# Query and output projections as three fp32r products of high and low parts, shared value and key weight buffers, row matmuls further behind

## The edit

The nine products (three output blocks, three input blocks) of each query and output projection are each three fp32r matmuls (high x high, low x high, high x low) into the same bank. ScalarE rounds the weights and x to the high part after they have been loaded to raw buffers, VectorE subtracts to get the low part; the turned attention output is rounded and subtracted by VectorE from PSUM. Wo is now loaded and split for each unit, Wq too. To make room, the value weights are loaded into the buffers of the key weights once the keys of the unit are done (the first unit uses other free tiles), the exponential has three buffers in place of four, the squares one in place of two. A background job of layer 1 queries is now one sequence with the closing of the unit below it, so that loads and splits stand ahead of their use. The row matmuls are due three chunks behind the negatives in the woven phase and four in the tail (one in the lead as before), and the maxima are planned to end two to three chunks earlier.

```diff
-E_SLOTS = 4
+E_SLOTS = 3
 SPACING = 2
 BACKLOG = 5
-MAX_SPAN = {"lead": (8, 4), "woven": (12, 7), "tail": (8, 9)}
+MAX_SPAN = {"lead": (8, 4), "woven": (12, 9), "tail": (8, 12)}
+ROWS_BEHIND = {"lead": 1, "woven": 3, "tail": 4}
...
     def project_q(u):
-        def loads():
-            o.note["q_loads", u] = (done["x_in"], tuple(done["xout"]))
-            o.add("q_loads", u)
+        def w_loads():
+            o.add("wq_loads", u)
+
+        def w_split():
+            o.note["wq_split", u] = done["x_in"]
+            o.add("wq_split", u)
+
+        def x_loads():
+            o.note["x_loads", u] = tuple(done["xout"])
+            o.add("x_loads", u)
+
+        def x_split():
+            o.note["x_split", u] = done["x_in"]
+            o.add("x_split", u)
 
         def q_task(m):
             def go():
@@ -163,13 +175,17 @@
                 done["x_in"] = job
                 split(u, m, ("q", u, m))
             return go
-        return [loads, Pause(2 if u == 2 * B - 1 else 1)] + [(NM, q_task(m)) for m in range(NM)]
+        q = [(NM, q_task(m)) for m in range(NM)]
+        if UNITS[u][0] == 0:
+            return [w_loads, x_loads, Pause(1), w_split, x_split, Pause(1)] + q
+        first, second = close(u - B)
+        return [w_loads] + first + [w_split] + second + [x_loads, Pause(2 if u == 2 * B - 1 else 1), x_split, Pause(1)] + q
...
-            o.note["kv_loads", u] = (done["w"], done["ctx"], done["wv"])
+            o.note["kv_loads", u] = max(done["w"], done["ctx"])
             o.add("kv_loads", u)
...
+        def v_loads():
+            o.note["v_loads", u] = done["w"]
+            o.add("v_loads", u)
+        tasks += [v_loads, Pause(2)]
...
-            if rest:
-                urgent.append((now[0] + rest, rows_task))
+            if g < 2:
+                rows_task()
             else:
-                rows_task()
+                urgent.append((now[0] + ROWS_BEHIND[phase(start_of[g])], rows_task))
...
-        tasks = [combine]
+        def w_loads():
+            o.add("wo_loads", u)
+
+        def w_split():
+            o.note["wo_split", u] = done["wo"]
+            o.add("wo_split", u)
+        tasks = [w_split]
         if layer == 0:
-            tasks += [fuse, fuse_exp, fuse_probs, Pause(1), probs_rows]
-        else:
-            tasks.append(Pause(1))
...
-        return tasks
+        return [w_loads] + ([fuse, fuse_exp, fuse_probs] if layer == 0 else []) + [Pause(1)], tasks
...
-        combine, *rest = close(u)
-        combine()
+        o.add("combine", u)
         if layer == 0:
-            add_job(rest + project_q(B + b), due_of(B + b))
+            add_job(project_q(B + b), due_of(B + b))
             if b + 2 < B:
                 add_job(project_q(b + 2), due_of(b + 2))
             if b % PARTS == 1 and b + 3 < B:
@@ -386,7 +412,8 @@
             if b % PARTS == 0 and b + 2 < B:
                 add_job(project_kv(B + b + 2), due_of(B + b + 2), "kv")
         else:
-            add_job(rest, window_of(start_of[place[(u, 0)]] + 16 * PER_GROUP * NG // PER_GROUP) if b + 2 < B else len(windows))
+            first, second = close(u)
+            add_job(first + second, window_of(start_of[place[(u, 0)]] + 16 * PER_GROUP * NG // PER_GROUP) if b + 2 < B else len(windows))
...
-        w_o = [sb(f"w_o{l}", [P, NM, D]) for l in range(2)]
-        w_q = sb("w_q", [P, NM, D])
+        w_o = [sb("w_o_hi", [P, NM, D], F32R), sb("w_o_lo", [P, NM, D], F32R)]
+        w_q = [sb("w_q_hi", [P, NM, D], F32R), sb("w_q_lo", [P, NM, D], F32R)]
+        w_q_raw, w_o_raw = sb("w_q_raw", [P, NM, D]), sb("w_o_raw", [P, NM, D])
         w_text = sb("w_text", [P, NE, D + IP])
         w_ip = sb("w_ip", [P, NE, D])
-        v_text = sb("v_text", [P, NE, D + IP])
-        v_ip = sb("v_ip", [P, NE, D])
-        x_in = sb("x_in", [P, NM, SQ])
+        x_raw = sb("x_raw", [P, NM, SQ])
+        x_in = [sb("x_in_hi", [P, NM, SQ], F32R), sb("x_in_lo", [P, NM, SQ], F32R)]
+        o_t = [sb("o_t_hi", [P, NM, SQ], F32R), sb("o_t_lo", [P, NM, SQ], F32R)]
...
-        squares = sb("squares", [P, 2, E], BF16)
+        squares = sb("squares", [P, E], BF16)
...
+        def v_weights(u):
+            return (first_v_text, first_v_ip) if u == 0 else (w_text, w_ip)
...
+        SPLITS = {"wq_split": ("wq", w_q_raw, w_q, wq_nth), "x_split": ("x", x_raw, x_in, unit_nth), "wo_split": ("wo", w_o_raw, w_o, wo_nth)}
+        LOADED = {"wq": s_wq, "x": s_x, "wo": s_wo}
...
                         if m == 0:
-                            e.wait_ge(s_x, x_loaded(u))
-                            e.wait_ge(s_wq, x_loaded(u))
+                            e.wait_ge(s_lo["wq"], 2 * wq_nth[u] + 2)
+                            e.wait_ge(s_lo["x"], 2 * unit_nth[u] + 2)
                         bank_free("q", u, m)
-                    mm = e.matmul(bank[bank_of["q", u, m]][0:w, 0:SQ], w_q[0:MW[k], k, P * m:P * m + w], x_in[0:MW[k], k, :],
-                                  start=(k == 0), stop=(k == NM - 1))
+                    for i, (wj, xj) in enumerate(((0, 0), (1, 0), (0, 1))):
+                        mm = e.matmul(bank[bank_of["q", u, m]][0:w, 0:SQ], w_q[wj][0:MW[k], k, P * m:P * m + w], x_in[xj][0:MW[k], k, :],
+                                      start=k == 0 and i == 0, stop=k == NM - 1 and i == 2)
...
-                        e.wait_ge(s_wo, 16 * 4 * NM)
+                        e.wait_ge(s_lo["wo"], 2 * wo_nth[u] + 2)
                         bank_free(*key)
-                    mm = e.matmul(bank[bank_of[key]][0:w, 0:SQ], w_o[layer][0:MW[k], k, P * m:P * m + w], o_t[0:MW[k], k, :],
-                                  start=(k == 0), stop=(k == NM - 1))
+                    for i, (wj, oj) in enumerate(((0, 0), (1, 0), (0, 1))):
+                        mm = e.matmul(bank[bank_of[key]][0:w, 0:SQ], w_o[wj][0:MW[k], k, P * m:P * m + w], o_t[oj][0:MW[k], k, :],
+                                      start=k == 0 and i == 0, stop=k == NM - 1 and i == 2)
...
-                        if sq_count >= 2:
-                            e.wait_ge(s_sq, sq_count - 1)
-                        e.activation(squares[:, sq_count % 2, :].rearrange("p (x y) -> p x y", x=2),
+                        if sq_count:
+                            e.wait_ge(s_sq, sq_count)
+                        e.activation(squares.rearrange("p (x y) -> p x y", x=2),
...
+                elif kind in SPLITS:
+                    name, raw, (hi, lo), nth_of = SPLITS[kind]
+                    e.wait_ge(LOADED[name], 16 * NM * (nth_of[s[1]] + 1))
+                    if note[s] >= 0:
+                        e.wait_ge(s_bg, note[s] + 1)
+                    for h, f in zip(rows_of_chunks(hi), rows_of_chunks(raw)):
+                        e.activation(h, f, ACT.Copy).then_inc(s_hi[name], 1)
...
+                elif kind in SPLITS:
+                    name, raw, (hi, lo), nth_of = SPLITS[kind]
+                    for i, (h, f, r) in enumerate(zip(rows_of_chunks(hi.bitcast(F32)), rows_of_chunks(raw), rows_of_chunks(lo))):
+                        e.wait_ge(s_hi[name], 2 * nth_of[s[1]] + i + 1)
+                        e.tensor_tensor(r, f, h, ALU.subtract).then_inc(s_lo[name], 1)
                 elif kind == "turn" and s[3] == (ST if UNITS[s[1]][0] == 0 else 0):
                     _, u, m, _ = s
                     w, key = MW[m], ("turn", u, m)
                     e.wait_ge(s_bg, job[key] + 1)
-                    e.tensor_copy(o_t[0:w, m, :], bank[bank_of[key]][0:w, 0:SQ]).then_inc(s_free, 1)
+                    turned = bank[bank_of[key]][0:w, 0:SQ]
+                    e.tensor_copy(o_t[0][0:w, m, :], turned).then_inc(s_turned, 1)
+                    e.wait_ge(s_turned, turn_nth[u, m] + 1)
+                    e.tensor_tensor(o_t[1][0:w, m, :], turned, o_t[0].bitcast(F32)[0:w, m, :], ALU.subtract).then_inc(s_free, 1)
...
+                elif kind == "wq_loads":
+                    u = s[1]
+                    if wq_nth[u]:
+                        e.wait_ge(s_lo["wq"], 2 * wq_nth[u])
+                    for m in range(NM):
+                        e.dma_start(w_q_raw[0:MW[m], m, :], a[f"wq{UNITS[u][0]}"][P * m:P * m + MW[m], :]).then_inc(s_wq, 16)
+                elif kind == "wo_loads":
+                    u = s[1]
+                    if wo_nth[u]:
+                        e.wait_ge(s_lo["wo"], 2 * wo_nth[u])
+                    for m in range(NM):
+                        e.dma_start(w_o_raw[0:MW[m], m, :], a[f"wo{UNITS[u][0]}"][P * m:P * m + MW[m], :]).then_inc(s_wo, 16)
+                elif kind == "x_loads":
                     u = s[1]
                     layer, b = UNITS[u]
-                    x_job, xouts = note[s]
+                    xouts = note[s]
                     src = a["xT"][batch_of(u)][:, queries_of(u)] if layer == 0 else x1_scr[b]
-                    if x_job >= 0:
-                        e.wait_ge(s_bg, x_job + 1)
+                    if unit_nth[u]:
+                        e.wait_ge(s_lo["x"], 2 * unit_nth[u])
```

(58 more changed lines are left out.)

44 lines of the change are left out of this document (23 added, 21 removed).

## What the kernel has to compute

```python
# layer 0 (layer 1: W.T in place of W, text = first 77 tokens, no qsem/sem/mask, two plain attentions added)
q   = heads(x @ W_q); k_t = heads(text @ W_k); v_t = heads(text @ W_v)
probs_t  = softmax(q @ k_t.T * attn_scale)
text_out = probs_t @ v_t
k_ip = heads(ip @ W_k_ip); v_ip = heads(ip @ W_v_ip)            # ip: the last 4 tokens
qsem = l2norm(probs_t @ text); sem = qsem @ l2norm(ip).T
probs_ip = softmax(q @ k_ip.T * attn_scale + 0.5 * sem) * mask
out = (text_out + probs_ip @ v_ip) @ W_out + b_out + x
```

## The kernel as it stood

| | |
|---|---|
| median of 3 runs | 3769.2 us (3766.31 to 3769.49) |
| the profiled execution, its span | 3765.7 us, 3763.9 us |
| TensorE busy | 3510.4 us, 93% |
| VectorE, ScalarE, GpSimd busy | 2153.6 us (57%), 1690.4 us (45%), 1055.8 us (28%) |
| the chain that ended last | TensorE 82%, VectorE 12% |
| TensorE's waits for row_parts before 600, from 600 to 3400, behind 3400 us | 11.1, 71.0, 38.1 us |
| 3500 to 3764 us: busy time of TensorE, VectorE | 193.9, 197.7 us |
| ScalarE's exponential to prob_hi, VectorE's subtract to prob_lo, both 128x512 | 595 ns, 724 ns (mean) |
| instructions of the output projection, of the query projection | 288, 288 |

### Profiler output for the unedited kernel

How to read it: one execution, slowest core, us unless ns; L and a number is a source line. 1 busy time by engine, 2 the same in 40 slices (tenths; PEclk the granted TensorE clock), 3 DMA queues, 4 the chain that set the end, 5 groups by cost and what they waited for, 6 DMA issues and landing times.

```text
span 3763.9 us, 65090 instructions
## 1 busy us (share of the span) xinstructions
PE 3510.4 (93%) x24688; PEld 2923.8 (78%) x24688; DVE 2153.6 (57%) x5505; ACT 1690.4 (45%) x3724; POOL 1055.8 (28%) x889
## 2 busy tenths in 40 slices
PE   6999999999999999999998999999999999999877
PEld 3878878877777778778787787877888888888644
DVE  4444445556555565655655556555565655555777
ACT  0333323444443444444444344544444555455655
POOL 2111010333332222323332322233323222222344
PEclk8999999999999999999999999999999999999988
DMA  5428324235432224226542222423543222222131
GB/s 171 121 75 74 92 79 125 62 67 72 79 105 73 54 64 120 56 73 70 72 125 60 61 61 60 125 60 69 78 57 79 52 45 49 65 47 53 38 85 39
DMA packets 637727, 283.25 MB, mean 75 GB/s; under 512 B 462604, under 2 KB 592476, under 8 KB 637410
## 3 DMA queue, kind: packets, MB, share of 16 engines
q1 hardware_dynamic: 637416, 279.08, 35.0%
HBM read 199.96 MB, written 79.04 MB: 74 GB/s over the span
## 4 chain that ended last, share of the span: by engine, by line
PE 82%; DVE 12%; issue 2%; DMA 2%; ACT 1%; POOL 1%; SPq 0%; POOLq 0%; DVEq 0%; ACTq 0%
PE acc L883 8%; PE acc L890 8%; PE acc L885 7%; PE acc L886 7%; PE acc L891 7%; PE acc L884 6%; PE score L853 4%; PE spare L934 3%; PE score L934 3%; PE score L855 3%; PE av L921 3%; PE av L925 3%; PE score L971 2%; PE spare L971 2%; PE score L1007 2%
## 5 line engine op out<-in xcount | busy, mean ns | idle before, releaser
L1076 ACT ACTIVATE prob<-score 128x512 f32<-128x512 f32 x1219 | 730.3, 599 | 1773.2 <-PE score L855 1771.1
L1380 POOL TENSOR_TENSOR prob_lo<-prob,prob_hi 128x512 fp32r<-128x512 f32 x593 | 772.7, 1304 | 1655.3 <-ACT prob_hi L1079 1655.1
L883 PE MATMUL acc<-tok_v,prob_hi 128*128 128x300 f32 x2240 | 929.9, 415 | 1.2 <-POOL tok_lo L1409 0.7
L885 PE MATMUL acc<-tok_lo,prob_hi 128*128 128x256 f32 (+1 forms) x2560 | 763.2, 298 | 0.6 <-POOL tok_lo L1409 0.6
L890 PE MATMUL acc<-tok_v,prob_lo 128*128 128x278 f32 (+1 forms) x2560 | 750.8, 293 | 8.5 <-DVE prob_lo L1141 8.5
L1079 ACT ACTIVATE prob_hi<-score 128x512 fp32r<-128x512 f32 x1219 | 725.4, 595 | 0.0
L886 PE MATMUL acc<-tok_lo,prob_hi 128*128 128x256 f32 (+1 forms) x2560 | 722.4, 282 | 0.0
L891 PE MATMUL acc<-tok_v,prob_lo 128*128 128x256 f32 (+1 forms) x2560 | 721.4, 282 | 0.0
L884 PE MATMUL acc<-tok_v,prob_hi 128*128 128x256 f32 x2240 | 631.9, 282 | 0.0
L1141 DVE TENSOR_TENSOR prob_lo<-prob,prob_hi 128x512 fp32r<-128x512 f32 x687 | 497.3, 724 | 93.1 <-ACT prob_hi L1079 91.9
L885 PEld LDWEIGHTS acc<-tok_lo,prob_hi 128*128 128x128 f32 (+1 forms) x2560 | 489.2, 191 | 9.3 <-issue 7.5
(11 more groups left out here) (265 smaller groups left out, 5090.8 us busy)
## 6 DMA issues: line engine op xcount, KB each, us to landing
k_ring<-k_scr SPq DMA_DIRECT2D x160, 384.0 KB
tok_v<-v_scr SPq DMA_DIRECT2D x160, 176.0 KB, 3.3
v_ring<-v_scr SPq DMA_DIRECT2D x160, 148.5 KB, 3.4
ctx_t<-in_ctxT SPq DMA_DIRECT2D x8, 2048.0 KB, 10.1
q_ring<-q_scr SPq DMA_DIRECT2D x160, 96.0 KB
v_scr<-v_stage SPq DMA_DIRECT2D x32, 440.0 KB, 2.5
k_scr<-part_bf SPq DMA_DIRECT2D x32, 384.0 KB, 2.5
v_scr<-v_stage SPq DMA_DIRECT2D x36, 330.0 KB, 9.3
```

Source lines behind the costliest of these rows:

```text
L883: e.matmul(out_a[:, 0:SEG + VCOLS], p_hi, tok_v[0:kk, c, seg, v_lo:v_lo + SEG + VCOLS], start=first, stop=False)
L885: e.matmul(out_a[:, t0:t0 + SEG], p_hi, tok_lo[0:kk, c, seg * SEG:(seg + 1) * SEG], start=False, stop=False)
L1076: e.activation(prob[:, es, :], bank_s[:, :], ACT.Exp, scale=SCALE)
L1380: e.tensor_tensor(prob_lo[:, ps, :], prob[:, es, :], prob_hi.bitcast(F32)[:, ps, :], ALU.subtract).then_inc(s_low[1], 1)
```

## Expected

TensorE was taken to bound the kernel, 3510 us busy of 3764. Issue time 40, row waits 60, tail 15 and clock 10, less 12 for splits, made 113 us less, 3769 to 3656; predicted 3655, range 3615 to 3705.

## On the chip

Run time went down by 2.7%.

The changed kernel takes 3667.9 us (median of 4 runs, 3665.2 to 3670.6), the kernel before 3768.3 us on the same chip: a ratio of 0.9734, with a 95% interval of 0.9717 to 0.9751, 100 us less. The forecast was 3655 us in a range of 3615 to 3705.

A forecast was written before the change was run, and what follows sets the result against it.

The forecast's parts named there:

- largest term: TensorE's waits for row_parts ahead of the row matmuls, 600 to 3400 us: 60 of 71 us counted as gain.
- they fit into three steps: Between 600 and 3400 us, waits for row_parts 1 to 3 us long fit into three steps; 60 of 71 us go.
- The clock term: TensorE's clock, 0.98 where the row waits lie and 1.00 where there are none, may give back 10 us.
- The term for the tail: In the tail, VectorE busy 198 of 264 us, a moved wait often makes another: 15 of 38 us gained.
- The issue time: In both projections, 288 products on TensorE take 0.36 us each in place of 0.50: 40 us less.
- three products at the end of the kernel: On the chain that ended last, six fp32 matmuls take 1.49 us, so a product takes 0.50 us.
- The added work: Splits cost about 50 us on ScalarE and 80 on VectorE; holdups take back 10 to 15 us; weight reloads count nothing.
- the strongest way to end slower: Splits queued ahead of exponentials on ScalarE and VectorE stall TensorE, 48 x 3 us: 3873 us; chance of slower 0.03.

## Looking back

### Why the sum came out near and its largest term had another cause

**What bounds the kernel: right.** TensorE is the bound: 3510 us busy of 3764 before, and every gain came as less busy or less idle time of TensorE. Its busy time fell by 44 us, its idle time by 56 us, together 99 us of the 100 measured.

**The main cause of the outcome is the earlier plan of the maxima, and the prediction did not name it.** It reasoned that TensorE's 120 us of waits for row_parts (the split negatives of a group's maxima) go because the row matmuls stand three chunks behind the negatives in place of one. The runs say otherwise. With the maxima planned two chunks earlier (three in the tail) and nothing else the kernel before falls from 3775.3 to 3702.2 us, by 73 us, while with the larger distance and nothing else it falls by 16 us, to 3759.4. Both together give 70 us, and with the rows due one chunk behind again the changed kernel took 3675.2 us against 3667.9, which is not clear of the noise. The step that failed is the one from "the waits are 1 to 3 us long" to "they fit into three steps": it looked at the wait and not at what stands behind it. The rows are followed by a cast on VectorE that the group's first score needs; the larger distance alone left 2.4 us from the row matmuls to that score in place of 6.8, and 57.7 us of waits of the scores appeared where 72 us of the row matmuls had been.

**Why the earlier plan works.** It shortens the way from the maxima to row_parts. Counted in chunks by which the maxima end ahead of their group, it took a median of 9.2 us at the 7 of before, 5.6 at the 9 of the change, 4.1 at 11 and 8.3 at 15; the waits for row_parts were 72, 7, 17 and 50 us, and the time against the kernel before was 73 us less at 9, 60 us less at 11 and 27 us more at 15. A head takes 8 chunks, so 15 has the place within a head of 7. At 7 and at 15 the negatives stand in VectorE's queue behind copies of projected blocks that themselves wait for TensorE: of the 420 us (at 15: 414 us) that VectorE sat idle between the last maxima and the negatives of the 129 woven groups, 240 (250) passed ahead of such copies, and only 59 of 193 at 9 and 29 of 134 at 11. Turned heads stand there too, 0.73 per group at 7 and 0.74 at 15 in the planned order and hardly one at 9 or 11, but VectorE sat idle only 24 us ahead of theirs at 7.

Two things keep this from being fully shown. At 9 the planned order also puts the row matmuls a median of 2 chunks behind the negatives in place of 1, so the 73 us of the plan hold some distance; at 11 it is 1 chunk as before, and the 60 us there are the plan's alone. And at 15 the eight maxima of a group are squeezed into 6 chunks where they otherwise spread over 10, so the 27 us can be the squeeze; that row_parts is slow again at the old place is what this run adds. Lead as such was not varied with the spread held.

**The clock term fits.** The prediction counted 10 us for it. With both row changes alone TensorE was busy 12 us less than before (3498.2 against 3510.4 us) with the same 24688 matmuls, and the granted clock from 659 us to the beginning of the tail was 0.990 in place of 0.987. These are one trace each; over whole runs it was 0.978 or 0.979 in four runs with both row changes and 0.972 to 0.979 in seven of the kernel before.

**The term for the tail was wrong.** The prediction took 15 of the 38 us of row waits there as gain. The part behind the last chunks of layer 0 took 243.3 us before and 243.2 us after: the row waits went, and 18.8 us behind prob_lo came, from the same engine, VectorE, which is busy 194 of these 243 us. With the tail's settings put back the whole kernel took 3671.1 us, 3 us more. The prediction's reason (a wait moved in a stretch that VectorE fills comes back as another) was right, and it discounted too little. The traces of the single parts also say which part costs: from the kernel before the tail went from 243 to 235 us with the plan alone, to 250 with the distance alone and to 238 with both, and the changed kernel with rows due one chunk behind has 236 in place of 243. The larger distance lengthened the tail in each pair, by 3 to 7 us, one trace each.

**The issue time was right per product, partly by luck, and not all of it arrived.** The prediction took 0.50 us for an fp32 product and 3 x 0.12 us for the three fp32r matmuls, 0.14 us each and 40 us in all. Among other matmuls the two forms are 0.147 us apart on average, but not evenly: 0.07 to 0.08 us for most weight tiles and 0.37 us for those of 128 rows and 64 columns. The prediction's three products at the end of the kernel had none of these, and a slower one of 64 rows among them. With fp32 products put back and everything else kept the changed kernel took 3695.8 us, so the form is worth 28 us in the whole kernel. Of the missing 12 to 14 us a lower granted clock (0.991 against 0.994 from 659 us to the tail; over whole runs 0.976 to 0.978 against 0.978 to 0.981) is worth about 8 by estimate, and the 27 products of the tail, where the time stayed at 243.2 against 243.9 us, some 4; this division is reckoned from traces and was not tried.

**The added work cost nothing, where 10 to 15 us were set aside.** The size of the work was estimated well (80 us on VectorE and 50 us on ScalarE, measured 71 and 47). The kernel with all splits, reloads and shared buffers but fp32 products is 5 us faster than the one with the row changes alone (3695.8 against 3700.8). TensorE now waits 9.5 us for the split of x in the start and 5.8 us in the tail, but before it waited 6.4 us for w_q in the start and 12.7 us for x: the transfers whose ends were seen directly are now seen through the splits. No slowdown by stalls in the in-order queues, the strongest way to end slower, showed in the time.

**Why the sum still came out near.** The prediction had 85 us for row waits (60, 15 and 10 of clock), 40 for the form and 12 back; measured are 70, 28 and about 5 gained, 103 us between kernels of which the first took 3770 us in that comparison. Inside the 70 the idle time fell by 54 us where 75 were counted: 72 us of row waits went from the woven phase, but its idle time fell by only 46. The first two terms were too large, the last too pessimistic, so that 113 stood against 100 is in part luck.

### What to carry to other kernels

- When a wait of the bounding engine is to be removed by putting the consumer later, follow the result to the next consumer first: the slack between producer and last consumer is fixed, and moving the middle step only divides it. Here 57.7 us of new waits stood behind the middle step.
- In a periodic schedule try the place of a short chain within the period before its lead. Two settings that differ by one period and two that differ by half a one separate lead from place in two runs, if nothing else moves: here the setting one period earlier also squeezed the maxima from 10 chunks into 6.
- When one number of a plan is changed, count in the planned order what else it moved: maxima two chunks earlier also put the row matmuls 2 chunks behind the negatives, though they were due 1 behind.
- Price a replacement of instructions in their place and for every shape of tile, from the start of the one ahead to the start of one several places behind: to the first one behind the two forms were 0.086 us apart here, to the fourth 0.147.

### What the runs showed of the hardware

- Three fp32r matmuls in place of one fp32 product (two instructions) saved 0.37 us with a weight tile of 128 rows and 64 columns, and 0.07 to 0.08 us with tiles of 128x128, 64x128 and 64x64, 256 columns moving, among other matmuls. The tiles of 128x64 are two ninths of the products and bring more than half of the mean of 0.147 us.
- In the changed kernel the start of an fp32r matmul with 64 rows came 0.21 us behind its predecessor with 128, and the following switch back cost another 0.21 us, against 0.12 us between like matmuls.
- VectorE's cast of 128x4 elements into row_parts has a median of 0.19 us, but 50 of the 160 in the kernel before took over 0.6 us, the longest 2.4. Each of the 50 overlapped an operation of GpSimd and ended a median of 39 ns after it. The one at 1997.44 us above, 1.93 us long, ended at 1999.37; GpSimd's timeline in the kernel before has these two:

```profile
1997.41 0.67 POOL L1386 TENSOR_TENSOR part_r<-part_f,part_bf 64x256 f32<-64x256 f32 x1 [5.99 <-DVE part_bf L1152]
1998.05 1.28 POOL L1380 TENSOR_TENSOR prob_lo<-prob,prob_hi 128x512 fp32r<-128x512 f32 x1
```

  The second ended at 1999.33. The Trainium skill, "SBUF — State Buffer", section "Who interferes with whom", says that a cast of VectorE can take the port pair shared with GpSimd and then waits until the other's whole instruction is over. The trace agrees with that, a median of 39 ns from end to end, and this cast sat through two instructions of GpSimd in a row. In the kernel with the earlier plan alone 23 of 160 were long, and the 160 took 49 us in place of 79, so a part of the shorter path to row_parts is this.
